# Histograms of a sort: half of the low-digit masks formed on ScalarE as sign steps

## The chip, the core and the metric

The kernel runs on one core of one Trainium2 chip. The metric is the device time of one execution in microseconds. A core has TensorE (PE, its weight loads listed apart as PEld), VectorE (DVE), ScalarE (ACT), GpSimd (POOL) and SyncE (SP), each with its own stream of instructions; they meet only through semaphores and transfers.

## The reference

Four graph layers over one graph of 6250 nodes and 100000 edges, 128 features each, with a residual and a layer norm after each. What matters here is what all four share:

```python
edge_index = jnp.stack([src, dst])
deg = jnp.maximum(jax.ops.segment_sum(jnp.ones(dst.shape, jnp.float32), dst, num_segments=6250), 1.0)
x = _layernorm(x + _L0_gnn_ref(x, edge_index, ...), axis=-1)    # attention, segment softmax by dst
x = _layernorm(x + _L1_gnn_ref(x, edge_index_t, ...), axis=-1)  # attention, sums by src
x = _layernorm(x + _L2_gnn_ref(x, edge_index, ...), axis=-1)    # 8-head attention, softmax by src
x = _layernorm(x + _L3_gnn_ref(x, ..., src, dst, edge_type_200), axis=-1)  # typed edge sums by dst, twice
```

Each layer gathers rows of one end of every edge and sums over the edges of the other end. The kernel therefore sorts the edges by `src` and by `dst` first, on the device, and each pass then works on sorted edges.

## The kernel before, in words

`build` runs its stages one behind the other, with a barrier at the end of each: `constants`, `load_weights`, `sort_edges`, then `load_step` and the passes over the edges (`attention_pass`, `edge_score_pass`, `sum_pass`) with a `node_step` behind each. The change lies in `sort_edges` alone.

`sort_edges` is a counting sort of both keys (`KEYS = (DST, SRC)`). The entries lie in 832 columns (`T`) of 128 partitions: 49 columns (`NT`) of one self entry per node, and 783 (`UT`) of edges and padding, in 98 steps (`US`) of `UG = 8` columns, the last of 7. A key has a low digit (its lowest 7 bits, `low`) and a high digit (the rest, 49 values, `high`).

The histogram counts the keys. For each key and step, VectorE makes eight one-hot masks of the low digit (L468, 128x128, fp16: does column c of `wide` equal this partition's digit?) and one instruction makes the eight one-hots of the high digit (`high_hots`, L459, 128x392). TensorE multiplies mask by one-hot, block by block (L265), and adds all 783 products of a key in PSUM (`ps_pre[k][:, 0]`): entry [c, n] is the number of edges with low digit c and high digit n. The masks have four buffers (`n % 4`); VectorE waits until `counted` shows the step three before as consumed. ScalarE's work ahead of this is to copy the transposed low digits (`low_rows`, L400); behind that it waits.

From the counts (L472, plus one for the self entry) TensorE forms prefix sums (L270, L271), VectorE the run starts `begin`, and `begin_i` (L485) releases GpSimd, which scatters the 49 columns of self entries (L665). At the same time VectorE makes one-hots of the self entries (`tile_at` L507, `slot_at` L511, 16 buffers) and TensorE sums them (L283), key after key. Then comes the ranking loop over the 196 steps (`units`), in which GpSimd scatters the sorted edges.

Of the kernel before, what the change touches and what calls it, by code (L numbers as in the profile page):

```python
# [15 lines left out]
F32 = mybir.dt.float32  # L16
# [4 lines left out]
ALU = mybir.AluOpType  # L21
ACT = mybir.ActivationFunctionType
AX = mybir.AxisListType

P = 128
N, E, D = 6250, 100000, 128
NT = -(-N // P)
# [6 lines left out]
POS = T * P  # L34
UT = T - NT
UG = 8
US = -(-UT // UG)
CODE = 8192
MID = float(POS // 2)
# [48 lines left out]
def wait_count(eng, sem, value):  # L88

    if value > 0:  # L90
        eng.wait_ge(sem, value)
# [35 lines left out]
def sort_edges(nc, c, src, dst, etype, lo_rows, sorted_dst, runs, etype_at):  # L127

    KEYS = (DST, SRC)
    with ExitStack() as st:  # L130
        kit = Kit(nc, st)
        ent = kit.sb("ent", [P, 3, T], I32)
        part = kit.sb("part", [P, 2, T], I32)
        low, high = kit.sb("low", [P, 2, T]), kit.sb("high", [P, 2, T])
# [3 lines left out]
        low_rows = kit.sb("low_rows", [TB, 2, NBLK, P], F16)  # L138
        wide = kit.sb("wide", [P, T], F16)
        tri16, ones16 = (kit.sb(n, [P, P], F16) for n in ("tri16", "ones16"))  # L140
        ident16 = c.ident16
        late16 = kit.sb("late16", [P, P], F16)
        lo = kit.sb("lo", [P, 4, UG, P], F16)
        hi = kit.sb("hi", [P, 4, UG, NT], F16)
        low_bc = kit.sb("low_bc", [P, 4, UG * P], F16)
        lo_t = kit.sb("lo_t", [P, 4, UG, P], F16)
        same = kit.sb("same", [P, 4, UG, P], F16)
        prefix = kit.sb("prefix", [P, 4, UG, NT], F16)
# [7 lines left out]
        tile_at = kit.sb("tile_at", [P, 16, T], F16)  # L156
# [12 lines left out]
        start = kit.sb("start", [TB, NBLK, 2, P])  # L169
# [4 lines left out]
        bank = [kit.ps(f"sort_ps{i}", [P, 512]) for i in range(8)]  # L174
        halves = lambda i: (bank[i][:, 0:T // 2], bank[i + 1][:, 0:T // 2])
        ps_same = [bank[i].rearrange("p (g e) -> p g e", g=4) for i in (0, 1)]
        ps_pre = [bank[2 + k][:, 0:UG * NT].rearrange("p (g n) -> p g n", g=UG) for k in (SRC, DST)]
        ps_base = bank[4][:, 0:UG * NT].rearrange("p (g n) -> p g n", g=UG)
        ps_sum = [bank[4 + k][:, 0:2 * NT].rearrange("p (g n) -> p g n", g=2) for k in (SRC, DST)]
        ps_lo = bank[5].bitcast(F16).rearrange("p (g e) -> p g e", g=UG)  # L180
        ps_out = halves(6)
        (filled, loaded, prep, made, turned, turn_copied, rows_out, onehot, counted, off, prefixed, begun, self_off,
         self_oh, self_mm, flag_ps, flagged, unflagged, derived_ps, derived, real_ps, started, run_out, pads_done,
         same_ps, same_done, perm_oh, perm_mm, back_in, back_ps, back_copied, code_done) = (
# [10 lines left out]
             "base_done", "pick_done", "place_done", "lo_ps", "lo_done"))  # L195
        mult_done, split_done, shaped = kit.sem("sort_mult_done"), kit.sem("sort_split_done"), kit.sem("sort_shaped")
        zeroed = kit.sem("sort_zeroed")
        *sent, self_sent = c.pool_dma[0:5]
        block = st.enter_context(nc.Block())

        def blocks(s):
            return range(min(UG, UT - s * UG))

        def col(s, g):
            return NT + s * UG + g
# [44 lines left out]
        def _(pe):  # L250
            pe.wait_ge(made, 2)
            for k in (SRC, DST):
                wait_count(pe, turn_copied, 2 * k)
                for h in range(2):
                    for i in range(4):
                        b = 4 * h + i
                        mm = pe.transpose(ps_same[h][0:TB, i], low[:, k, b * TB:(b + 1) * TB], c.ident[:])
                    mm.then_inc(turned, 1)

            for i, k in enumerate(KEYS):  # L260
                for s in range(US):
                    n = i * US + s
                    pe.wait_ge(onehot, n + 1)
                    for g in blocks(s):
                        mm = pe.matmul(ps_pre[k][:, 0], lo[:, n % 4, g], hi[:, n % 4, g],  # L265
                                       start=s == 0 and g == 0, stop=s == US - 1 and g == blocks(s)[-1])
                    mm.then_inc(counted, 1)
            for i, k in enumerate(KEYS):
                pe.wait_ge(off, i + 1)
                pe.matmul(ps_sum[k][:, 0], c.before[:], count[:, k], start=True, stop=True)  # L270
                pe.matmul(ps_sum[k][:, 1], c.ones[:], count[:, k], start=True, stop=True).then_inc(prefixed, 1)  # L271
# [3 lines left out]
            for k in KEYS:  # L275
                for i in range(NT):
                    n = self_no[k] + i
# [3 lines left out]
                    for h in range(2):  # L281
                        of = tile_at[:, n % 16, h * (T // 2):(h + 1) * (T // 2)]
                        mm = pe.matmul(flags[k][h], slot_at[:, n % 16], of, start=i == 0, stop=i == NT - 1)  # L283
                        if k == SRC:
                            mm = pe.matmul(ps_out[h], code_at[:, n % 16], of, start=i == 0, stop=False,
                                           skip_group_check=True)
                    mm.then_inc(self_mm, 1)

            for i, k in enumerate(KEYS):
# [3 lines left out]
                for h in range(2):  # L293
                    part_of = flag[:, k, h * (T // 2):(h + 1) * (T // 2)]
                    pe.matmul(halves(2)[h], tri16[:], part_of, start=True, stop=True)
                    mm = pe.matmul(halves(4)[h], ones16[:], part_of, start=True, stop=True)
                mm.then_inc(derived_ps, 1)
                pe.wait_ge(unflagged, 8 * i + 4)
                for h in range(2):
                    mm = pe.matmul(halves(2)[h], rest16[:], flag[:, k, h * (T // 2):(h + 1) * (T // 2)],  # L300
                                   start=True, stop=True)
# [4 lines left out]
                for b in range(NBLK):  # L306
                    mm = pe.transpose(ps_same[b // 4][0:TB, b % 4], real[:, k, b * TB:(b + 1) * TB], c.ident[:])
# [81 lines left out]
            for f in range(2):  # L389
                for b in range(NBLK):  # L390
                    mm = pe.transpose(bank[2 * f + b // 4][:, (b % 4) * P:(b % 4) * P + TB], back[:, b, :, f],
                                      c.ident[0:TB, 0:TB])
                mm.then_inc(back_ps, 1)

        @block.scalar
        def _(act):
            for k in (SRC, DST):
                for h in range(2):
                    act.wait_ge(turned, 2 * k + h + 1)
                    act.activation(low_rows[:, k, 4 * h:4 * h + 4], ps_same[h][0:TB], ACT.Copy)\  # L400
                       .then_inc(turn_copied, 1)
            flags = {DST: ps_out, SRC: halves(0)}
            for k in KEYS:
                act.wait_ge(self_mm, self_no[k] + NT)
                act.activation(flag[:, k, 0:T // 2], flags[k][0], ACT.Copy)
                act.activation(flag[:, k, T // 2:T], flags[k][1], ACT.Copy).then_inc(flagged, 1)

            def lane_hots(k, s):
                n = len(blocks(s))
                act.wait_ge(lo_ps[k], s + 1)  # L410
                wait_count(act, hist_done[k], s - 1)
                act.activation(lo[:, 2 * k + s % 2, 0:n], ps_lo[:, 0:n], ACT.Copy).then_inc(lo_done[k], 1)

            lane_hots(*units[0])
            for u, (k, s) in enumerate(units):
                b = 2 * k + s % 2
                for h in range(2):
                    act.wait_ge(same_ps, 2 * u + h + 1)
                    wait_count(act, base_done[k], s - 1)
                    act.activation(same[:, b, 4 * h:4 * h + 4], ps_same[h], ACT.Relu).then_inc(same_done, 1)  # L420
                    if h == 0:
                        act.wait_ge(hist_done[k], s + 1)
                        act.activation(prefix[:, b], ps_pre[k], ACT.Copy).then_inc(prefix_done[k], 1)
                if u + 1 < len(units):
                    lane_hots(*units[u + 1])
            act.wait_ge(perm_mm, UT)
            act.activation(code_out[:, 0:T // 2], ps_out[0], ACT.Copy)
            act.activation(code_out[:, T // 2:T], ps_out[1], ACT.Copy).then_inc(code_done, 1)
            for f in range(2):
                act.wait_ge(back_ps, f + 1)  # L430
                for h in range(2):
                    of = bank[2 * f + h].rearrange("p (b t) -> p b t", b=4)[:, :, 0:TB]
                    to = cols[:, f, h * (T // 2):(h + 1) * (T // 2)].rearrange("p (b t) -> p b t", b=4)
                    ins = act.activation(to, of, ACT.Copy)
                ins.then_inc(back_copied, 1)

        @block.vector
        def _(dve):
# [4 lines left out]
            dve.wait_ge(made, 1)  # L443
            dve.tensor_copy(low[:], part[:]).then_inc(made, 1)
            dve.wait_ge(made, 2)
            dve.tensor_single_scalar(part[:], ent[:, 0:2], 7, ALU.arith_shift_right).then_inc(made, 1)
            dve.wait_ge(made, 3)
            dve.tensor_copy(high[:], part[:]).then_inc(made, 1)
# [8 lines left out]
            def high_hots(k, s, b, sem):  # L457
                n, at = len(blocks(s)), col(s, 0)
                dve.tensor_tensor(hi[:, b, 0:n], replicate(high[:, k, at:at + n], 2, NT),  # L459
                                  replicate(wide[:, 0:NT], 1, n), ALU.is_equal).then_inc(sem, 1)  # L460

            for i, k in enumerate(KEYS):
                for s in range(US):
                    n = i * US + s
                    wait_count(dve, counted, n - 3)
                    for g in blocks(s):
                        at = col(s, g)
                        dve.tensor_single_scalar(lo[:, n % 4, g], wide[:, 0:P], low[:, k, at:at + 1], ALU.is_equal)  # L468
                    high_hots(k, s, n % 4, onehot)
            for i, k in enumerate(KEYS):  # L470
                dve.wait_ge(counted, (i + 1) * US)
                dve.tensor_single_scalar(count[:, k], ps_pre[k][:, 0], 1.0, ALU.add).then_inc(off, 1)  # L472
            n = 0
            for i, k in enumerate(KEYS):
# [28 lines left out]
            for k in KEYS:  # L503
                for i in range(NT):
                    n = self_no[k] + i
# [10 lines left out]
            for i, k in enumerate(KEYS):  # L516
# [32 lines left out]
                for h in range(2):  # L549
                    to, of = start[:, 4 * h:4 * h + 4], ps_same[h][0:TB]  # L550
                    dve.tensor_scalar(to[:, :, 0, :], of, BIG, BIG, ALU.mult, ALU.subtract)
                    ins = dve.tensor_scalar(to[:, :, 1, 0:P - 1], of[:, :, 1:P], BIG, BIG, ALU.mult, ALU.subtract)
# [1469 lines left out]
```

## Time and profile before

| What | us |
|---|---|
| median of 3 runs | 9526.43 (9507.42 to 9533.24) |
| the profiled execution | 9526.56 |
| its span in the trace | 9524.7 |
| busy in the span: PE / DVE / ACT / POOL | 4967.6 / 4567.2 / 1847.9 / 5395.4 |
| first histogram mask to last histogram product | 41.09 to 389.81 |

Busy time is the sum of the instructions' spans in the profile. A timeline row has the start and the length in microseconds, then engine, line, operation, tiles and how many in a row were merged (x8); in brackets it has how long the engine sat idle before it, and what released it. A group row has total busy time in us and the mean of one in ns.

### The profile page before, as it was taken

What the parts mean: (1) busy time and instruction counts of PE and PEld (TensorE: products, weight loads), DVE (VectorE), ACT (ScalarE), POOL (GpSimd) and SP (SyncE); (2) the same over time, 40 slices, a digit from 0 to 9 for tenths busy, and PEclk for the clock granted to TensorE, in tenths of its full rate; (3) what the DMA queues carried; (4) which work ended last, traced back from release to release, by engine and by line L of the source; (5) the groups of instructions that cost most, each with busy time, mean ns of one, the idle gap of its engine ahead of it and who ended that gap; (6) DMA issues with size and microseconds to landing.
All of it is one profiled execution on the core that took longest, in us unless ns stands there. A gap on an engine that the chain in (4) does not pass through costs nothing. (4 is left out here: it accounts for less than half of the span.)

```text
span 9524.7 us, 112649 instructions
## 1 busy us (share of the span) xinstructions
PE 4967.6 (52%) x32998; PEld 4032.9 (42%) x32998; DVE 4567.2 (48%) x15755; ACT 1847.9 (19%) x4001; POOL 5395.4 (57%) x5311
## 2 busy tenths in 40 slices
PE   2367777766666663566665454554334334433322
PEld 1144444444556663565563444444233333322221
DVE  8866666654666665233233565555444343211113
ACT  0023333322222223111112111111222222211100
POOL 0235555544666663666663676665566665566664
PEclk9878888887877776555556676667666667655555
DMA  0011111114555552455553666665244443233332
GB/s 17 1 34 35 35 34 35 35 28 129 145 142 144 143 143 56 104 117 116 116 118 103 179 193 180 185 183 152 77 136 139 137 135 118 74 93 92 93 91 72
DMA packets 1304018, 990.43 MB, mean 104 GB/s; under 512 B 287713, under 2 KB 1192995, under 8 KB 1303411
## 3 DMA queue, kind: packets, MB, share of 16 engines
q0 software_dynamic: 183088, 352.33, 15.1%
q1 hardware_dynamic: 700995, 378.63, 14.2%
q10 hardware_dynamic: 419328, 252.26, 10.0%
q8 instruction: 273, 4.47, 0.2%
q14 instruction: 334, 2.74, 0.1%
HBM read 613.75 MB, written 368.79 MB: 103 GB/s over the span
## 5 line engine op out<-in xcount | busy, mean ns | idle before, releaser
L938 POOL DMA_INDIRECT l_rows<-tab,by_src x1664 | 1712.9, 1029 | 1014.9 <-issue 471.5
L670 POOL DMA_INDIRECT sorted_dst<-pay,place_i x783 | 834.1, 1065 | 832.8 <-DVE place_i L618 616.8
L938 POOL DMA_INDIRECT l_rows<-tab,by_dst x832 | 914.9, 1100 | 556.8 <-issue 229.7
L938 POOL DMA_INDIRECT l3a_rows<-tab,by_dst x832 | 804.0, 966 | 450.2 <-issue 230.1
L938 POOL DMA_INDIRECT l3b_rows<-tab,by_dst x832 | 793.5, 954 | 432.1 <-issue 232.6
L1084 PE MATMUL l_ps_z<-l_win,l_sel_t 128*128 128x128 f32 x3328 | 775.0, 360 | 52.0 <-DMA l_win<-win 18.0
L1385 PE MATMUL l3b_ps_o<-l3b_rows,l3b_sel 128*128 128x128 f32 x1664 | 364.4, 398 | 836.3 <-DVE l3b_sel L1412 445.5
L1385 PEld LDWEIGHTS l3b_ps_o<-l3b_rows,l3b_sel 128*128 128x128 f32 x1664 | 325.5, 296 | 875.6 <-DVE l3b_sel L1412 461.0
L1412 DVE TENSOR_SCALAR l3b_sel<-iota,by_dst 128x128 f32<-128x128 f16 x832 | 183.4, 297 | 1015.1 <-DMA lo_rows<-low_rows 905.4
L1084 PEld LDWEIGHTS l_ps_z<-l_win,l_sel_t 128*128 128x128 f32 x3328 | 624.1, 256 | 72.8 <-issue 37.5
L1093 PE MATMUL l_ps_o<-l_val,l_sel 128*128 128x132 f32 (+1 forms) x3328 | 608.5, 342 | 0.0
L1409 DVE TENSOR_SCALAR l3a_kind<-iota,etype_at 128x256 f16<-128x256 f16 x832 | 252.0, 303 | 724.1 <-DMA l_win<-win 649.9
L1382 PE MATMUL l3a_ps_c<-l3a_kind,l3a_sel 128*128 128x256 f16 x832 | 190.7, 375 | 746.3 <-DVE l3a_sel L1412 649.4
L1093 PEld LDWEIGHTS l_ps_o<-l_val,l_sel 128*128 128x128 f32 x3328 | 573.8, 254 | 0.3
L1265 PE MATMUL l_ps_o<-l_rows,l_sel 128*128 128x132 f32 x1664 | 437.7, 444 | 233.7 <-issue 126.3
L1258 PE MATMUL l_ps_x<-l_win,l_sel_t 128*128 128x4 f32 x1664 | 365.5, 343 | 252.0 <-DVE l_e L1311 176.3
L1315 DVE TENSOR_SCALAR l_sel<-iota,by_src,l_weight 128x128 f32<-128x128 f16 x832 | 246.8, 355 | 519.8 <-ACT l_weight L1295 288.5
L1258 PEld LDWEIGHTS l_ps_x<-l_win,l_sel_t 128*128 128x128 f32 x1664 | 377.3, 332 | 273.4 <-DVE l_sel_t L1305 209.3
L1265 PEld LDWEIGHTS l_ps_o<-l_rows,l_sel 128*128 128x128 f32 x1664 | 383.0, 333 | 240.8 <-issue 144.1
L1127 ACT ACTIVATE l_sums<-l_ps_o 128x528 f32<-128x528 f32 (+1 forms) x416 | 256.8, 617 | 1174.5 <-remote 672.4
L1188 DVE TENSOR_TENSOR l_val<-l_rows,l_val 128x512 f32<-128x512 f32 x416 | 283.7, 682 | 368.9 <-ACT l_val L1122 300.8
L1074 PE MATMUL l_ps_p<-ident,l_weight 16*128 16x16 f32 (+1 forms) x416 | 109.2, 263 | 637.6 <-ACT l_weight L1133 323.3
(412 smaller groups left out, 12685.4 us busy)
## 6 DMA issues: line engine op xcount, KB each, us to landing
parts<-l_sums ACTq DMA_DIRECT2D x416, 264.0 KB
l_win<-win SPq DMA_DIRECT2D x1664, 64.0 KB
parts<-l3a_sums SPq DMA_DIRECT2D x208, 512.0 KB
l_row<-slot_rows ACTq DMA_DIRECT2D x624, 128.0 KB
parts<-l_sums ACTq DMA_DIRECT2D x208, 272.0 KB
parts<-l3b_sums SPq DMA_DIRECT2D x208, 256.0 KB
low_bc<-lo_rows SPq DMA_DIRECT2D x194, 256.0 KB
l_rows<-tab,by_src POOLq DMA_INDIRECT x1664
```

The lines of the kernel that those rows point to most:

```text
L670: pool.indirect_dma_start(sorted_dst, bass.IndirectOffsetOnAxis(ap=place_i[:, 4 * DST + s % 4, g:g + 1], axis=0), pay[:, col(s, g), :], No ...
L938: pool.indirect_dma_start(rows[:, q, g, :], None, table, bass.IndirectOffsetOnAxis(ap=index[:, k * G + g:k * G + g + 1], axis=0))\
L1084: mm = pe.matmul(ps_z[k % 2][:, g], sel_t[:, k % 2, g], win[:, b, g], start=True, stop=dot)
L1093: mm = pe.matmul(ps_o[j % 2][:, g // 2, g % 2 * w:(g % 2 + 1) * w], sel[:, j % 3, g], val[:, j % 2, g], start=True, stop=True)
L1127: act.activation(sums[:, j % OB].rearrange("p (i g) w -> p i (g w)", i=2), ps_o[j % 2][:, :, 0:2 * w], ACT.Copy).then_inc(sums_done, 1)
L1188: dve.tensor_tensor(val[:, j % 2, :, 0:D].rearrange("p g (h d) -> p g h d", h=heads), rows[:, j % RING, :, v0:].rearrange("p g (h d) -> p ...
L1258: mm = pe.matmul(ps_x[k % 2][:, g], sel_t[:, k % 2, g], win[:, b, g], start=True, stop=True)
L1265: mm = pe.matmul(ps_o[j % 2][:, g // 2, g % 2 * w:(g % 2 + 1) * w], sel[:, j % 2, g], rows[:, j % RING, g], start=True, stop=True)
L1315: return dve.tensor_scalar(sel[:, j % 2, g], c.iota16[:, 0:P], real_slot[:, at:at + 1], weight[:, j % 2, g:g + 1], ALU.is_equal, ALU.mult)
L1382: pe.matmul(ps_c[k % 2][:, g], sel16[:, k % 2, g], kind[:, k % 2, g], start=True, stop=True)
L1385: mm = pe.matmul(ps_o[k % 2][:, g], sel[:, k % 2, g], rows[:, k % RING, g], start=True, stop=True)
L1409: dve.tensor_single_scalar(kind[:, k % 2, g], c.iota16[:], types[:, at:at + 1], ALU.is_equal)
```

## The change

VectorE makes the first four low-digit masks of each step as before. For the other blocks (four, in the last step three) ScalarE writes `Sign(wide + above)` into the same buffer, where `above` = 0.5 - `low`: +1 where the column is at or above the digit, -1 below. TensorE adds the products of those blocks in a PSUM bank of their own for each key (`ps_step`). Once both keys are through, VectorE copies the two sums into `steps`, and TensorE multiplies them by `rises`, a matrix that takes half the difference of neighbouring rows (row 0: half the sum of the first and the last), and adds the result onto the counts of the plain masks. `above` lies in buffers of `tile_at`, which is used only later. `rises` is built on VectorE from the identity by three small instructions behind its last mask. The first product by `before` now comes after both products by `rises`.

```diff
+UD = UG // 2
...
+        rises = kit.sb("rises", [P, P])
+        steps = kit.sb("steps", [P, 2, NT])
...
+        above = tile_at[:, 0:4].bitcast(F32).rearrange("p (k h) t -> p k (h t)", k=2)
+        ps_step = [bank[6 + i][:, 0:NT] for i in range(2)]
...
                     pe.wait_ge(onehot, n + 1)
-                    for g in blocks(s):
-                        mm = pe.matmul(ps_pre[k][:, 0], lo[:, n % 4, g], hi[:, n % 4, g],
-                                       start=s == 0 and g == 0, stop=s == US - 1 and g == blocks(s)[-1])
+                    for g in blocks(s)[:UD]:
+                        pe.matmul(ps_pre[k][:, 0], lo[:, n % 4, g], hi[:, n % 4, g],
+                                  start=s == 0 and g == 0, stop=False)
+                    pe.wait_ge(stepped, n + 1)
+                    for g in blocks(s)[UD:]:
+                        mm = pe.matmul(ps_step[i], lo[:, n % 4, g], hi[:, n % 4, g],
+                                       start=s == 0 and g == UD, stop=s == US - 1 and g == blocks(s)[-1])
                     mm.then_inc(counted, 1)
+            pe.wait_ge(rises_done, 3)
+            for i, k in enumerate(KEYS):
+                pe.wait_ge(steps_in, i + 1)
+                pe.matmul(ps_pre[k][:, 0], rises[:], steps[:, i], start=False, stop=True).then_inc(steps_out, 1)
...
+            act.wait_ge(prep, 6)
+            act.wait_ge(above_done, 1)
+            for i, k in enumerate(KEYS):
+                for s in range(US):
+                    n = i * US + s
+                    wait_count(act, counted, n - 3)
+                    for g in blocks(s)[UD:]:
+                        at = col(s, g)
+                        ins = act.activation(lo[:, n % 4, g], wide[:, 0:P], ACT.Sign, bias=above[:, k, at:at + 1])
+                    ins.then_inc(stepped, 1)
...
             dve.wait_ge(made, 2)
+            dve.tensor_scalar(above[:], low[:], -1.0, 0.5, ALU.mult, ALU.add).then_inc(above_done, 1)
...
-                    for g in blocks(s):
+                    for g in blocks(s)[:UD]:
                         at = col(s, g)
                         dve.tensor_single_scalar(lo[:, n % 4, g], wide[:, 0:P], low[:, k, at:at + 1], ALU.is_equal)
                     high_hots(k, s, n % 4, onehot)
+            dve.tensor_single_scalar(rises[:], c.ident[:], 0.5, ALU.mult).then_inc(rises_done, 1)
+            dve.wait_ge(rises_done, 1)
+            dve.scalar_tensor_tensor(rises[:, 1:P], c.ident[:, 0:P - 1], -0.5, rises[:, 1:P], ALU.mult, ALU.add)\
+               .then_inc(rises_done, 1)
+            dve.scalar_tensor_tensor(rises[:, 0:1], c.ident[:, P - 1:P], 0.5, rises[:, 0:1], ALU.mult, ALU.add)\
+               .then_inc(rises_done, 1)
             for i, k in enumerate(KEYS):
                 dve.wait_ge(counted, (i + 1) * US)
+                dve.tensor_copy(steps[:, i], ps_step[i]).then_inc(steps_in, 1)
+            for i, k in enumerate(KEYS):
+                dve.wait_ge(steps_out, i + 1)
                 dve.tensor_single_scalar(count[:, k], ps_pre[k][:, 0], 1.0, ALU.add).then_inc(off, 1)
```

## Rows read from the trace of the kernel before

**Rows 1.** The page of the profile: its span and instructions.

```profile
span 9524.7 us, 112649 instructions
```

**Rows 2.** Windows: stretch, its length, busy of each engine, clock, DMA share, GB/s.

```profile
350.00:389.00 39.00, 11.33 (x176) 8.41 (x176) 39.00 (x199) 0.00 (x0) 0.00 (x0) 1.00 0.00 1
```

**Rows 3.** The waits up to 395 us: sum, times, longest (us).

```profile
POOL sorted_dst L665 <- DVE begin_i L485: 360.7, 1, 360.7
```

**Rows 4.** Groups from 40 to 390 us: busy us, mean ns, idle before.

```profile
L468 DVE TENSOR_SCALAR lo<-wide,low 128x128 f16<-128x128 f16 x1566 | 320.4, 521 | 0.0
```

**Rows 5.** The timeline where the histogram begins: start, length (us).

```profile
36.95 1.03 DVE L446 TENSOR_SCALAR part<-ent 128x1664 int32<-128x1664 int32 x1
...
41.09 1.39 DVE L468 TENSOR_SCALAR lo<-wide,low 128x128 f16<-128x128 f16 x8
41.59 0.60 ACT L400 ACTIVATE low_rows<-sort_ps 104x512 f16<-104x512 f32 x1 [0.26 <-PE sort_ps L257]
42.39 0.56 DVE L459 TENSOR_TENSOR hi<-high,wide 128x392 f16<-128x392 f32 x1
42.87 1.39 DVE L468 TENSOR_SCALAR lo<-wide,low 128x128 f16<-128x128 f16 x8
...
43.01 0.52 PE L265 MATMUL sort_ps<-hi,lo 128*128 128x49 f16 x8 [1.45 <-DVE hi L459]
```

**Rows 6.** The timeline where the histogram ends.

```profile
387.77 0.52 PE L265 MATMUL sort_ps<-hi,lo 128*128 128x49 f16 x8 [1.26 <-DVE hi L459]
388.22 1.05 DVE L459 TENSOR_TENSOR hi<-high,wide 128x343 f16<-128x343 f32 x1
...
389.34 0.47 PE L265 MATMUL sort_ps<-hi,lo 128*128 128x49 f16 x7 [1.05 <-DVE hi L459]
...
389.85 0.21 DVE L472 TENSOR_SCALAR count<-sort_ps 128x49 f32<-128x49 f32 x1 [0.45 <-PE sort_ps L265]
...
392.26 1.18 POOL L665 DMA_INDIRECT sorted_dst<-pay,begin_i  x1 [360.70 <-DVE begin_i L485]
```

**Rows 7.** ScalarE's groups by form, whole kernel: busy us, mean ns.

```profile
L1133 ACT ACTIVATE l_weight<-l_diff 32x128 f32<-32x128 f32 x208 | 61.0, 293 | 38.1 <-issue 27.2 <-DVE l_diff L1184 10.9
...
L1699 ACT ACTIVATE n_gat_b<-n_gat_a,n_gat_shift,n_gat_std 128x128 f32<-128x128 f32 x49 | 19.6, 481 | 2.5 <-DVE n_gat_shift L1880 2.5
...
L1679 ACT ACTIVATE n_dot_self_l<-n_dot_pa,has_in 128x128 f32<-128x128 f32 x49 | 17.8, 363 | 0.0
...
L1678 ACT ACTIVATE n_dot_tab<-n_dot_pa 128x128 f32<-128x128 f32 x49 | 13.6, 277 | 62.7 <-DMA parts<-l_sums 26.8 <-DVE own L1902 18.4 <-PE n_dot_pa L1628 13.3
...
L1693 ACT ACT_TABLE_LOAD x10 | 12.8, 1283 | 5.0 <-PEq L1211 4.9
...
L1705 ACT ACTIVATE n_gat_a<-n_gat_b 128x896 f32<-128x896 f32 x7 | 6.6, 950 | 16.8 <-DVE n_gat_b L1887 13.7 <-issue 3.1
...
L1693 ACT ACTIVATE n_gat_std<-n_gat_moments,eps 128x7 f32<-128x7 f32 x14 | 3.7, 296 | 34.7 <-DVE n_gat_moments L1789 34.7
```

**Rows 8.** The timeline of ScalarE in the first node step.

```profile
3732.92 0.49 ACT L1693 ACTIVATE n_gat_std<-n_gat_moments,eps 128x7 f32<-128x7 f32 x2
3733.69 2.80 ACT L1699 ACTIVATE n_gat_b<-n_gat_a,n_gat_shift,n_gat_std 128x128 f32<-128x128 f32 x7 [0.28 <-DVE n_gat_shift L1880]
```

**Rows 9.** The timeline of the self one-hots behind the histogram.

```profile
394.77 0.44 DVE L507 TENSOR_SCALAR tile_at<-wide,self_at 128x832 f16<-128x832 f16 x1
...
415.36 0.46 DVE L507 TENSOR_SCALAR tile_at<-wide,self_at 128x832 f16<-128x832 f16 x1
...
424.17 0.44 DVE L507 TENSOR_SCALAR tile_at<-wide,self_at 128x832 f16<-128x832 f16 x1 [4.91 <-remote]
...
429.77 0.44 DVE L507 TENSOR_SCALAR tile_at<-wide,self_at 128x832 f16<-128x832 f16 x1 [5.00 <-remote]
...
453.80 0.97 POOL L665 DMA_INDIRECT sorted_dst<-pay,begin_i  x1 [0.30 <-issue]
...
464.40 0.43 DVE L507 TENSOR_SCALAR tile_at<-wide,self_at 128x832 f16<-128x832 f16 x1
```

More of the change, by code:

```diff
@@ L197, in sort_edges @@
         zeroed = kit.sem("sort_zeroed")
+        stepped, steps_in, steps_out, rises_done, above_done = (
+            kit.sem(f"sort_{n}") for n in ("stepped", "steps_in", "steps_out", "rises_done", "above_done"))
         *sent, self_sent = c.pool_dma[0:5]
```

## The prediction, made before the changed kernel ran

> **What bounds the kernel now.** I read the page first, for the size of things: a span of 9524.7 us on one core [rows 1]. The profiled execution as a whole took 9526.56 us, which is 0.13 us above the median of the three timed runs (9526.43), so a sum made against the profile can be read as a median. The three runs spread over 26 us (0.27%); a difference under about 0.3% cannot be told from no change.
>
> The change touches only the histogram loop of the sort, so I asked for that stretch next. The windows show VectorE busy without a gap while ScalarE does nothing at all and TensorE is busy for 29% [rows 2]. The waits say who depends on it: GpSimd's first scatter waits 360.7 us for `begin_i` [rows 3], and `begin_i` needs the counts of the histogram. Nothing else is under way in that time. The histogram lies on the path with its whole length, and VectorE sets its pace.
>
> The groups give 1566 low-digit masks [rows 4]. The mean duration there (521 ns) isn't a price: the ends drift while the starts keep a steady step, so I price by starts. Eight masks lie between 41.09 and 42.39, which is 0.1625 us each, and the high digits take 42.39 to 42.87, 0.48 us [rows 5]. TensorE's groups start at 43.01 (the first) and 387.77 (the 195th): 344.76 us over 194 steps, 1.777 us each [rows 5, 6]. The eight matmuls of a group span 0.52 us, so TensorE follows with room to spare.
>
> **The change, part by part.** There are 98 groups a key, 97 of eight blocks and one of seven. VectorE keeps four masks of each group: 784 x 0.1625 + 196 x 0.477 = 220.9 us instead of some 348. (0.477 is the step of 1.777 less eight masks.)
>
> ScalarE gets 97 x 4 + 3 = 391 signs a key, 782 in all, each 128x128 from SBUF to SBUF with a per-partition bias. No row shows exactly this form, so I bound its start-to-start step from three sides.
> - From a short one with the same bias: the Sqrt on 7 columns takes 0.296 us alone [rows 7], and two in a row span 0.49 [rows 8], so a step is 0.194. The slope per column from 128 to 896 columns is (950 - 293) / 768 = 0.855 ns [rows 7]. 0.194 + 121 x 0.855 ns = 0.297.
> - From the form with bias and scale pointers, 128x128 in SBUF: seven span 2.80 us with a last one of 0.48, so a step is (2.80 - 0.48) / 6 = 0.387 [rows 7, 8]. One pointer less is 363 - 277 = 86 ns less [rows 7]: 0.301.
> - From the form without any pointer, 293 ns alone [rows 7]: plus 86 for the bias, less the overlap of 481 - 387 = 94 that the second form shows: 0.285.
>
> I take 0.295, the middle of the three. Four signs then cost 1.18 us, VectorE's half 4 x 0.1625 + 0.477 = 1.127: ScalarE becomes the engine that sets the step, by a narrow margin. 782 x 0.295 = 230.7 us.
>
> Start: ScalarE's last copy of `low_rows` starts at 41.59 and lasts 0.60 [rows 5]; with the overlap the first sign starts near 42.10. The bias tile `above` is one more VectorE pass over 128x1664 ahead of the histogram, as long as its neighbours, 1.03 us [rows 5]. It is done near 38, long before ScalarE is free, and moves VectorE's first mask from 41.09 to 42.15. That costs nothing, since VectorE ends some 10 us of work before ScalarE; if VectorE set the pace it would cost its 1.06.
>
> End: last sign done at 42.10 + 230.7 + 0.09 = 272.9. TensorE starts some 0.14 later and has three matmuls left, 0.3 us: the last count is in PSUM at 273.35. Before, it was there at 389.34 + 0.47 = 389.81 [rows 6]. That is 116.5 us earlier.
>
> Tail: the counts now go through a copy of the sign sums (0.21, as L472 [rows 6]), a handover to TensorE, and a 49-column fp32 product, before the add of one. The three small operations that build `rises` are covered by VectorE's lead over ScalarE, which the four buffers allow to be up to three groups, some 3.5 us. Uncovered they would cost about 0.6. The way from the add at 389.85 to GpSimd's scatter at 392.26 is 2.4 us over two handovers and some eight short operations [rows 6]; the new part is about a copy, a product and a handover, which I put at 1.0 us, between 0.5 and 1.5. TensorE's extra waits (`stepped` in the middle of a group) hold up nothing but the matmuls behind them, and those are behind the same signs anyway; the next group's masks come early.
>
> A function that isn't in the table loaded costs one load of 1.28 us [rows 7]. Copy runs ahead of the signs and Copy and Relu behind, so the bounds are 0 and 2.6; I take 0.
>
> Sum: 9526.56 - 116.5 + 1.0 = 9411.1 us, 1.2% less.
>
> The Trainium skill, page ScalarE: Activation LUTs, section Rules for kernel authors, speaks against the change: it wants cheap elementwise work on VectorE, and has about 0.3 us to be budgeted for every ACTIVATE with a pointer bias plus 0.83 ns an element. That would be an estimate of 0.406 us a sign, 318 us in all, and a total near 9499. The section What ACT_TABLE_LOAD costs of the same page says that neighbours overlap by about 93 ns; the seven in 2.80 us [rows 8] show this overlap (94 ns), so the budget counts it twice over for signs in a row.
>
> **The rivals.**
> 1. *VectorE remains the pace setter.* If a sign takes 0.282 us or less, ScalarE needs no more than VectorE's 220.9 us, 9.8 less than forecast: 9401. The lowest of my three bounds comes near this.
> 2. *Signs with one pointer don't overlap.* Each then costs its whole duration, 293 + 86 = 0.379 us [rows 7]: 296.4 us, 65.7 more than forecast, 9477. For it: the overlap is read at another function and another form. Against: two forms show it, one with just a bias pointer [rows 8]. This is also how the page's budget rule would act here.
> 3. *Slower than before.* The gain is gone when a sign takes (389.81 - 0.44 - 1.0 - 42.10) / 782 = 0.443 us. It needs Sign with fp16 on both sides to be as long as the two-pointer form alone, 0.481 [rows 7], and not to overlap: 782 x 0.481 = 376.1 us, 145.4 more than forecast, 9556. Every start-to-start row speaks against it.
> 4. *The slow stretch behind the histogram doesn't come back in the same length.* The self one-hots of the first key start at 394.77 and the second key's at 464.40 [rows 9]. The first 33 tiles come in 20.6 us, 0.624 each; then VectorE makes one per 5.60 us (424.17 to 429.77) for most of the time up to GpSimd's last self scatter at 453.80. No row says why. If this hangs on the time since GpSimd began, it simply moves forward with everything. If it hangs on where the program stands, it may go: 49 x 0.624 = 30.6 instead of 69.6 us, 39 less, 9372. Or it may hold from the first tile to the last scatter: 59.0 / 5.60 = 10.5 tiles, and the remaining 38.5 at 0.624: 83 instead of 69.6 us, 9424.
> 5. *It doesn't do what it says*: the stage behind waits on something else. Against it, rows 2 and 3: no other engine and no transfer is under way in the stretch. I leave this with almost nothing.
>
> **How the numbers follow.** Forecast 0.62 (9411, own range 9398 to 9424: the bounds 0.285 and 0.301 give 9403 and 9416, the tail and loads some 2 more, and runs scatter by 13 to either side). Rival 1: 0.10. Rival 2: 0.08. Rival 3: 0.03. Rival 4: 0.07 for the stretch gone, 0.08 for longer. Rival 5: 0.02. The range 9372 to 9440 takes the forecast, rival 1, the longer stretch and the upper half of the vanished one, somewhat over 8 in 10; 9477 is left out. Faster by over 0.3% (below 9498): all but rivals 3 and 5, 0.95. Within 0.3%: 0.02. Slower: 0.03.
>
> **What would show it.** In the changed profile: signs starting 0.295 us apart, ScalarE without a gap from 42 to 273, VectorE with short waits for `counted` in each group; groups of TensorE 1.18 us apart; the first self scatter near 276.5 instead of 392.26; then the same stages, all 115 us earlier. I am wrong if the signs start over 0.32 apart, if ScalarE waits for TensorE at each group's start, or if the time from the first self scatter to the second key's one-hots isn't again some 72 us.

## The result: 9383.25 us where 9411 was forecast

| | before | after |
|---|---|---|
| median of 10 runs, us | 9509.42 (9461.92 to 9576.21) | 9383.25 (9346.13 to 9413.79) |
| ratio of after to before | | 0.9855 (95%: 0.9826 to 0.9884) |
| profiled execution, us | 9526.56 | 9423.08 |

The changed kernel is 1.45% faster, 126 us between the medians. The forecast was 115.5 us. The time lies in the stated range (9372 to 9440), but outside the range of the forecast's own case (9398 to 9424). Ten runs also show what three had not: the unchanged kernel spreads over 114 us, not 26, and its median is 17 us lower than the one I started from. Of all the runs below one counts as a slow one and is left out of its ratio, the slowest of `high16` (9451.84 us).

**The histogram.** The groups up to 300 us first (busy us, mean ns, idle before), which answer to [rows 4]:

```profile
span 9421.3 us, 112670 instructions
```

```profile
L425 ACT ACTIVATE lo<-wide,tile_at 128x128 f16<-128x128 f16 x782 | 228.4, 386 | 0.0
L494 DVE TENSOR_SCALAR lo<-wide,low 128x128 f16<-128x128 f16 x784 | 148.8, 269 | 0.0
...
L276 PE MATMUL sort_ps<-hi,lo 128*128 128x49 f16 x782 | 68.1, 219 | 118.1 <-ACT lo L425 117.8
L272 PE MATMUL sort_ps<-hi,lo 128*128 128x49 f16 x784 | 67.2, 218 | 7.5 <-DVE hi L485 7.2
```

TensorE now waits 117.8 us for the signs and 7.2 for VectorE's one-hots: ScalarE sets the pace, with no idle time. The timeline where it begins answers to [rows 5]:

```profile
36.90 1.03 DVE L471 TENSOR_SCALAR tile_at<-low 128x1664 f32<-128x1664 f32 x1
...
41.96 0.74 DVE L494 TENSOR_SCALAR lo<-wide,low 128x128 f16<-128x128 f16 x4
42.03 8.27 ACT L425 ACTIVATE lo<-wide,tile_at 128x128 f16<-128x128 f16 x28
42.62 0.56 DVE L485 TENSOR_TENSOR hi<-high,wide 128x392 f16<-128x392 f32 x1
```

28 signs in 8.27 us with a last one of 0.386 make a step of (8.27 - 0.386) / 27 = 0.292 us. Where it ends answers to [rows 6]:

```profile
267.68 2.72 ACT L425 ACTIVATE lo<-wide,tile_at 128x128 f16<-128x128 f16 x9
...
270.46 0.31 PE L276 MATMUL sort_ps<-hi,lo 128*128 128x49 f16 x3 [0.36 <-ACT lo L425]
270.59 1.14 PE L282 MATMUL sort_ps<-steps,rises 128*128 128x49 f32 x4
270.81 0.21 DVE L504 COPY steps<-sort_ps 128x49 f32<-128x49 f32 x1 [2.52 <-PE sort_ps L276]
271.27 0.21 DVE L507 TENSOR_SCALAR count<-sort_ps 128x49 f32<-128x49 f32 x1 [0.25 <-PE sort_ps L282]
...
274.17 1.18 POOL L700 DMA_INDIRECT sorted_dst<-pay,begin_i  x1 [242.61 <-DVE begin_i L520]
```

The last sum is done at 270.46 + 0.31 = 270.77 us, where 273.35 was forecast. From there to the first self scatter it takes 3.40 us, against 2.45 before (389.81 to 392.26): the copy of the sums and the difference product cost 0.95 us. The first scatter comes 118.1 us earlier.

**The stretch behind it** came back as it was, moved by 118 us. The one-hots of the second key start at 346.34 instead of 464.40 us, and the step of 5.60 us is there again, as in [rows 9]:

```profile
297.29 0.46 DVE L542 TENSOR_SCALAR tile_at<-wide,self_at 128x832 f16<-128x832 f16 x1
300.53 0.49 DVE L542 TENSOR_SCALAR tile_at<-wide,self_at 128x832 f16<-128x832 f16 x1 [2.61 <-PE sort_ps L298]
306.13 0.44 DVE L542 TENSOR_SCALAR tile_at<-wide,self_at 128x832 f16<-128x832 f16 x1 [4.95 <-issue]
311.73 0.44 DVE L542 TENSOR_SCALAR tile_at<-wide,self_at 128x832 f16<-128x832 f16 x1 [5.00 <-issue]
...
335.74 0.97 POOL L700 DMA_INDIRECT sorted_dst<-pay,begin_i  x1 [0.30 <-issue]
...
346.34 0.43 DVE L542 TENSOR_SCALAR tile_at<-wide,self_at 128x832 f16<-128x832 f16 x1
```

**Where the two profiles part.** They differ by only 103.4 us in their spans although the scatter came 118.1 earlier. I took the length of each stage from the first instruction of its function to the first of the next. One stage stands out, `load_step`, which the change doesn't touch: 78.2 us before, 106.6 after, so 28.4 longer. The stages behind it were 19 us shorter (7305.8 and 7286.6), and the ranking loop 5 longer. The windows show why (stretch, length, busy PE, PEld, DVE, ACT, POOL, granted clock, DMA share, GB/s); first a stretch of the kernel before, then one of the kernel after:

```profile
2180.00:2195.00 15.00, 14.28 (x60) 7.48 (x59) 0.00 (x0) 7.72 (x20) 0.00 (x0) 1.00 0.48 131
```

```profile
2082.00:2097.00 15.00, 14.95 (x35) 7.03 (x35) 0.00 (x0) 4.53 (x11) 0.00 (x0) 0.50 0.39 106
```

TensorE is the busy engine here. In one profile it was granted its full clock, 2.4 GHz, from 2170 us on, in the other it kept 1.2 GHz through the whole stage, in which it was busy for 95.7 of 107 us. The same product (L869 before, L904 after) took 475 ns a matmul in the one, 715 in the other:

```profile
L869 PE MATMUL load_po<-w,load_xt 128*128 128x256 f32 x98 | 38.2, 475 | 0.0
```

```profile
L904 PE MATMUL load_po<-w,load_xt 128*128 128x256 f32 x98 | 59.9, 715 | 0.0
```

### The profile page after: what moved, and what is told of

Its sections match the earlier page's. It is cut to its first block and busy times, and to the rows that moved or that the text cites. A ratio compares the mean times of both kernels' runs of the same rounds, so it can differ in the third digit from the quotient of the medians.

```text
span 9421.3 us, 112670 instructions
## 1 busy us (share of the span) xinstructions
PE 4966.4 (53%) x33002; PEld 4024.1 (43%) x33002; DVE 4451.8 (47%) x14979; ACT 2078.2 (22%) x4783; POOL 5427.6 (58%) x5311
## 5 line engine op out<-in xcount | busy, mean ns | idle before, releaser
L973 POOL DMA_INDIRECT l_rows<-tab,by_src x1664 | 1739.3, 1045 | 959.4 <-issue 473.6
L1417 PEld LDWEIGHTS l3a_ps_c<-l3a_kind,l3a_sel 128*128 128x128 f16 x832 | 92.4, 127 | 806.2 <-DVE l3a_sel L1447 667.1
```

Of the source, the lines that this page charges most:

```text
L973: pool.indirect_dma_start(rows[:, q, g, :], None, table, bass.IndirectOffsetOnAxis(ap=index[:, k * G + g:k * G + g + 1], axis=0))\
L1417: pe.matmul(ps_c[k % 2][:, g], sel16[:, k % 2, g], kind[:, k % 2, g], start=True, stop=True)
```

## The experiments

The kernels ran in four sets; those of one set share a chip and its runs of the kernel before. The chips differ: the kernel before had medians of 9392, 9501, 9385 and 9500 us in the four sets (the first and the third on the same chip). So ratios are compared, and of the traces times from the start of the span.

**1. The same two kernels again.** No edit.

> The changed kernel, unaltered. Theory A (the histogram alone is shorter, by 118 us up to the first self scatter, and the rest of the difference between medians is scatter of the later stages): ratio to the kernel before 0.9876, give or take 0.003; in its profile the first self scatter lies at 274.2 us again, and the stage load_step, which took 78 us in the profile before and 107 in the profile after, takes either. Rival B (a later stage gains or loses by the change too): ratio at or below 0.985 with later stages shorter than in any profile of the kernel before, or load_step at about 107 us again in every profile of a changed kernel.

Measured: 9277.29 us, ratio 0.9874 (0.9851 to 0.9898), first self scatter at 274.07 us, `load_step` 77.7 us.

> The kernel before, unaltered, timed against itself. Theory A: ratio 1.000 within its interval, which says what a single comparison of this kernel can tell; the first self scatter at 392.3 us; load_step at 78 to 107 us. Rival B: load_step at 78 us again, and only there.

Measured: 9396.56 us, ratio 0.9996 (0.9978 to 1.0014), first self scatter at 391.83 us, `load_step` 106.6 us. The two lengths of `load_step` have changed places between the kernels. Theory A holds, and rival B is out in both its forms: the interval of the ratio lies above 0.985. Behind `load_step` the four kernels of this set took 7162 us (the changed one), 7170 (the one before), 7189 and 7182 (the two of number 2), so nothing there follows the change.

**2. Another split of the masks.**

```diff
-UD = UG // 2
+UD = UG // 2 + 1        (five_masks)
+UD = UG // 2 - 1        (three_masks)
```

> The changed kernel with five masks of each step on VectorE and three signs on ScalarE (UD = 5). Theory: the step is the longer of the two engines' work, VectorE's 5 x 0.1625 + 0.477 = 1.29 us against ScalarE's 3 x 0.292. VectorE works 980 x 0.1625 + 196 x 0.477 = 252.8 us from 41.96 on, so the first self scatter comes near 298.5 us, 24 us later than in the changed kernel (274.2). Rival (handovers between three engines set the step): about as early as in the changed kernel.

Measured: 9295.68 us, ratio 0.9887 (0.9856 to 0.9917). The wait of GpSimd for `begin_i`:

```profile
POOL sorted_dst L700 <- DVE begin_i L520: 267.9, 1, 267.9
...
ACT lo L425 <- PE sort_ps L276: 57.2, 187, 0.6
```

The first scatter came at 299.34 us (forecast 298.5), and now ScalarE waits, for buffers.

> The changed kernel with three masks of each step on VectorE and five signs on ScalarE (UD = 3). Theory: ScalarE works 978 x 0.292 = 285.6 us from 42.03 on, the first self scatter comes near 331.5 us, 57 us later than in the changed kernel. Rival (a sign has a fixed handover per step in it): less than 57 us later.

Measured: 9328.0 us, ratio 0.9936 (0.9911 to 0.996). First scatter at 331.45 us (forecast 331.5). Its waits:

```profile
PE sort_ps L276 <- ACT lo L425: 184.1, 196, 1.0
DVE lo L494 <- PE sort_ps L276: 75.9, 186, 0.5
```

Both sizes come out of the same two prices within 1 us. The step is the longer of the two engines' shares; handovers add nothing that shows.

**3. The price of a sign by itself.** In the kernel before, 600 activations that nobody reads, beside the histogram.

```diff
+            for n in range(150):
+                wait_count(act, scr, n - 3)
+                for g in range(4):
+                    to, of = scratch[:, n % 4, g], wide[:, 0:P]
...
+                        ins = act.activation(to, of, ACT.Sign, bias=low[:, 0, 4 * n + g:4 * n + g + 1])
...
+                        ins = act.activation(to, of, ACT.Sign)
...
+                        ins = act.activation(to, of, ACT.Copy)
```

> The kernel before, with 600 idle-time activations of ScalarE on 128x128 fp16 into a scratch tile beside the histogram: 200 Sign with a bias from a tile, 200 Sign without, 200 Copy, in groups of four with a wait on the group three before, as in the changed kernel. From the rows before: 0.292, 0.2 and 0.2 us from start to start. If reading the same tile from ScalarE disturbs VectorE, its masks take more than 0.1625 us in this stretch; theory: they don't, and the first self scatter stays at 392 us.

The groups of that run:

```profile
L410 ACT ACTIVATE scratch<-wide,low 128x128 f16<-128x128 f16 x200 | 58.5, 385 | 0.0
L412 ACT ACTIVATE scratch<-wide 128x128 f16<-128x128 f16 x200 | 39.9, 292 | 0.0
L414 ACT ACTIVATE scratch<-wide 128x128 f16<-128x128 f16 x200 | 39.9, 292 | 0.0
```

ScalarE had no idle time, so busy time by count is the step: 0.292 us with the bias tile, 0.200 without, and Copy costs what Sign does. The bias pointer costs 92 to 93 ns, which was put at 86. The first self scatter stayed at 392.20 us: ScalarE reading the same tile doesn't slow VectorE. (The whole took 9500.32 us, a single run.)

**4. High digits in fp16.**

```diff
-        low, high = kit.sb("low", [P, 2, T]), kit.sb("high", [P, 2, T])
+        low, high = kit.sb("low", [P, 2, T]), kit.sb("high", [P, 2, T], F16)
```

> The changed kernel, with the high digits kept as fp16 instead of fp32, so that both operands of the high one-hots (392 columns, 0.477 us from start to start) are 16 bits wide. If the instruction runs faster on them, VectorE's part falls towards 4 x 0.1625 + 0.27 = 0.92 us a step, but ScalarE's 1.168 still sets the step, so the first self scatter stays at 274 us; in the ranking loop VectorE isn't the bound either. Theory: same as the changed kernel within 0.3%, with ScalarE without a gap. Rival (VectorE and ScalarE are coupled through TensorE, and a faster VectorE helps): first self scatter several us earlier.

Measured: four runs from 9307.56 to 9451.84 us, ratio 0.9895 (0.9839 to 0.9951), too wide for the 0.3% of the forecast; first scatter at 274.35 us. The instruction is no faster on two 16-bit operands (start of VectorE's timeline there):

```profile
42.78 0.56 DVE L485 TENSOR_TENSOR hi<-high,wide 128x392 f16<-128x392 f16 x1
43.26 0.74 DVE L494 TENSOR_SCALAR lo<-wide,low 128x128 f16<-128x128 f16 x4
```

0.48 us from start to start, as with fp32. So this run doesn't test what a faster VectorE would do.

**5. A third engine.** Two of the eight blocks on GpSimd, as plain masks.

```diff
-UD = UG // 2
+UD, UP = 3, 5
...
+                    for g in blocks(s)[UD:UP]:
+                        at = col(s, g)
+                        ins = pool.tensor_single_scalar(lo[:, n % 4, g], wide[:, 0:P], low[:, k, at:at + 1],
+                                                        ALU.is_equal)
+                    ins.then_inc(pooled, 1)
```

> The changed kernel, with the eight blocks of a step shared by three engines: three masks on VectorE, two on GpSimd, three signs on ScalarE. Theory (engines are independent, the step is the longest share): VectorE 3 x 0.1625 + 0.477 = 0.965 us, ScalarE 0.876, GpSimd up to 0.48 a mask; the first self scatter near 42 + 196 x 0.965 + 4 = 235 us, 39 us earlier than in the changed kernel. Rival (GpSimd is slow at this, or it and VectorE hold each other up in SBUF): the step is longer than 1.17 us and the scatter later than 274 us.

Measured: 9367.41 us, ratio 0.9977 (0.9957 to 0.9997), first self scatter at 356.15 us. The rival was right:

```profile
L709 POOL TENSOR_SCALAR lo<-wide,low 128x128 f16<-128x128 f16 x391 | 312.6, 818 | 0.0
```

A mask took 0.8 us on GpSimd, five times VectorE's 0.1625. The forecast holds only up to 0.48, and no row gave GpSimd's price. The starts lie 0.58 to 1.09 us apart for nine masks in ten, with VectorE at work beside it. So this run doesn't tell a slow GpSimd from one that VectorE holds up; but the shortest step, 0.58, is above 0.48 too.

**6. What makes the stretch behind the histogram slow.** Four kernels, each the changed one with GpSimd's 49 self scatters handled in another way. First, counted on four semaphores:

```diff
-                                        pay[:, i, :], None).then_inc(self_sent, 16)
+                                        pay[:, i, :], None).then_inc(self_sent[i % 4], 16)
```

> The changed kernel, with the 49 self scatters of GpSimd counted on four semaphores in turn (13 landings each) instead of one. The slow stretch of the self one-hots (one tile per 5.60 us from about 24 us after the first scatter until after the last) begins about when the sixteenth scatter has landed, when the one semaphore passes 256. Theory S1 (the one semaphore's value or its traffic is what slows the others): the stretch is gone, the second key's one-hots start near 308 us instead of 346, and the kernel is some 38 us faster than the changed one. Theory S2 (it is the scatters as such, by the time since they began): no difference, 346 us.

Measured: 9375.51 us, ratio 0.9867 (0.9821 to 0.9914). The stretch is there unchanged (second key at 346.89 us), and S1 falls:

```profile
302.71 0.44 DVE L543 TENSOR_SCALAR tile_at<-wide,self_at 128x832 f16<-128x832 f16 x1 [4.30 <-PE sort_ps L299]
308.31 0.44 DVE L543 TENSOR_SCALAR tile_at<-wide,self_at 128x832 f16<-128x832 f16 x1 [4.82 <-PE sort_ps L299]
```

Then held back:

```diff
             pool.wait_ge(made, 8)
+            pool.wait_ge(self_oh, 2 * NT)
```

> The changed kernel, with GpSimd's self scatters held back until the self one-hots of both keys are made. Theory S2 (scatters slow the handovers of VectorE and TensorE): the one-hots of both keys run undisturbed and end near 343 us instead of 381; the scatters then run from 343 to 405, and the slow stretch, if it hangs on time since their start, begins near 367 in the derived values behind. The first ranking scatter comes between 380 and 418; gain 0 to 38 us. Theory S3 (the stretch hangs on the place in the programs of VectorE and TensorE, not on GpSimd): the second key's one-hots start at 346 us again.

Measured: 9366.48 us, ratio 0.9863 (0.9832 to 0.9894). The last tile came at 336.1 us instead of 381.4: without scatters beside them both keys' one-hots run through, and S3 falls. But the way from there to the first ranking scatter took 74.4 us instead of 36.9. The scatters now ran there (337.83 to 402.94), and VectorE's waits grew some 25 us into them, the longest to 32.36 us, which ended behind the last scatter:

```profile
336.10 0.44 DVE L542 TENSOR_SCALAR tile_at<-wide,self_at 128x832 f16<-128x832 f16 x1
...
408.85 0.57 DVE L633 TENSOR_TENSOR picked<-sort_ps,hi 128x392 f32<-128x392 f32 x1 [32.36 <-remote]
410.49 0.96 POOL L706 DMA_INDIRECT sorted_dst<-pay,place_i  x1 [6.59 <-DVE place_i L653]
```

Then spread over the ranking loop:

```diff
+                if s % 2 == 0:
+                    i = s // 2
+                    pool.indirect_dma_start(sorted_dst, bass.IndirectOffsetOnAxis(ap=begin_i[:, DST, i:i + 1], axis=0),
+                                            pay[:, i, :], None).then_inc(self_sent, 16)
```

> The changed kernel, with GpSimd's 49 self scatters taken out of the stretch behind the histogram: one goes behind the ranking scatters of every other step, where GpSimd works 10.2 of some 14.6 us a step. Theory S2 (a long run of scatters slows the handovers between VectorE and TensorE): no slow stretch, the one-hots of both keys take some 60 us instead of 105, the derived values behind them take 37 us as in the changed kernel (74 when the scatters ran there), and the first ranking scatter comes near 373 us instead of 418: some 45 us faster than the changed kernel, ratio near 0.983 to the kernel before. Rival: the extra scatters fill GpSimd in the ranking loop and give it back there, up to 49 x 1.27 = 62 us.

Measured: 9300.33 us, ratio 0.9907 (0.9882 to 0.9932), against 0.9874 for the changed kernel.

```profile
371.37 1.18 POOL L702 DMA_INDIRECT sorted_dst<-pay,place_i  x1 [339.92 <-DVE place_i L653]
```

The first ranking scatter came at 371.37 us, as forecast (373). And the rival came true, and by more than its 62 us: from first to last ranking scatter it took 1674 us, against 1559 to 1600 in the fifteen other profiles, so 74 us or more were given back. TensorE's mean granted clock in this loop was 0.80, against 0.82 to 0.85 in the others; whether the extra scatters alone made the loop longer is not shown. The last arrangement is in number 8.

**7. Dense work for the clock in `load_step`.**

```diff
+            for i in range(28):
+                pe.matmul(po[0], c.ident16[:], c.iota16[:], start=True, stop=True)
             for j in range(BATCHES):
                 pe.wait_ge(x_in[j], 32 if j == BATCHES - 1 else 16)
```

> The changed kernel, with 28 dense fp16 matmuls of 256 columns, whose result nobody reads, ahead of TensorE's loop in load_step. In six profiles so far this stage took 78 us (granted clock rising to 1.00 on the way) or 107 (0.50 throughout), whichever the kernel. Theory (whether the clock rises there is chance, and dense work tips it): the stage takes about 80 us with the clock at 1.00 from its first third on; the medians move by less than 0.2%. Rival: it stays at 0.50 in spite of them, and takes 112.

Measured: 9257.33 us, ratio 0.9847 (0.9815 to 0.9878), `load_step` 77.2 us. The window of its middle:

```profile
2045.00:2060.00 15.00, 14.27 (x62) 7.76 (x62) 0.00 (x0) 7.73 (x20) 0.00 (x0) 1.00 0.45 122
```

> The changed kernel with the dense matmuls in load_step once more. Theory: load_step at 77 us in every profile, ratio 0.986 give or take 0.002. Rival: the clock rises by chance there too, and this profile shows 107 or more.

Measured: 9394.13 us, ratio 0.9873 (0.9832 to 0.9914), `load_step` 78.3 us. The three profiles with the dense matmuls (the third is number 8) show 77 to 78 us. But seven of the other thirteen do too; four show 107 and two 88. Three out of three would happen by chance about once in six, (7/13)^3. That the matmuls tip the clock is not shown.

**8. Batches with pauses, and the changed kernel for the third time.**

```diff
             for i in range(NT):
+                if i in (16, 32):
+                    pool.wait_ge(self_oh, 50 if i == 16 else 2 * NT)
```

> The changed kernel with the dense matmuls in load_step, and with GpSimd's self scatters in three batches: 16 at once, 16 when 50 self one-hots are made, 17 when all 98 are. Theory (the slow stretch begins some 22 us into a run of scatters, and a pause resets that): no slow stretch, the one-hots end near 338 us, the last batch runs from there to 360, the first ranking scatter comes near 372 us, and the ranking loop keeps its 1560 to 1600: 40 us less than with the dense matmuls alone. Rival (the count of scatters is what matters, or the pause is too short): the one-hots still hit steps of 5.60 us, and the first ranking scatter comes after 390.

Measured: 9342.84 us, ratio 0.9832 (0.9777 to 0.9886). No slow stretch: the last tile came at 340.35 us, and the ranking loop kept its length (1585 us).

```profile
293.67 0.97 POOL L702 DMA_INDIRECT sorted_dst<-pay,begin_i  x1 [0.30 <-issue]
306.34 0.97 POOL L702 DMA_INDIRECT sorted_dst<-pay,begin_i  x1 [11.69 <-DVE slot_at L546]
...
340.35 0.47 DVE L542 TENSOR_SCALAR tile_at<-wide,self_at 128x832 f16<-128x832 f16 x1
...
375.54 0.96 POOL L707 DMA_INDIRECT sorted_dst<-pay,place_i  x1 [10.06 <-DVE place_i L653]
```

> The changed kernel unaltered, for the third time, on the same chip as the one with dense matmuls. Theory: ratio 0.9876 to the kernel before, 0.1 to 0.2% slower than with the dense matmuls. Rival (the change gives more than the 118 us of the histogram): 0.985 or less.

Measured: 9396.82 us, ratio 0.9884 (0.9836 to 0.9931), first ranking scatter at 417.36 us, `load_step` 87.6 us. By the trace the batches bring the first ranking scatter 42 us forward (375.54 against 417.36). The medians of the two are 54 us apart in this set, though the intervals of the ratios overlap. It has the lowest ratio of all the versions that ran, and by the timeline it is better than both kernels; by the measured times that isn't shown.

## Where the prediction missed, and what it had right

- *The base of the sum, 9526.56 us, and "runs scatter by 13 to either side".* This is the step that failed. I took one profiled execution, which lay at the median of three runs (9526.43), as the first term of the sum, and the kernel's scatter from the same three. Ten runs have a median of 9509.42 and span 9462 to 9576. Of the 28 us between forecast and result, 17 are this term (9526.43 less 9509.42), 3 the histogram, and 8 are left: the difference between medians is 126 us, the trace's is 118. These 8 lie within what was measured, since the interval of the ratio is 28 us to either side. Moved by the 17 us, the forecast's own range would be 9381 to 9407 and hold the result.
- *The range 9372 to 9440.* That it holds the result is in part luck. Its lower end was there for rival 1 and for a slow stretch that goes, and neither happened.
- *How large the gain is.* Weighted by their intervals, the three comparisons of the two kernels give 0.9869 (0.9852 to 0.9886), 118 us of 9509 are 0.9876, and the forecast's 115.5 are 0.9879. All are the same within what was measured.
- *What the scatter is made of.* `load_step` took 78, 88 or 107 us, whichever kernel ran, at a mean granted clock of 0.79, 0.68 or 0.50 (without dense matmuls). The ranking loop took 1559 to 1600 us, at mean clocks of 0.82 to 0.85. These two stages alone can move a run by 70 us, and the stages behind them differ by up to 53 us between profiles of one set (7221 and 7274). The profile before had `load_step` at its shortest and the longest stages behind it, so a sum against one profiled execution inherits its luck, good and bad.
- *ScalarE sets the step at 0.295 us a sign.* Right: 0.292, and five and three masks in its place gave what the same prices say. The full-duration rival (0.379) is out: a sign lasts 0.386 us, and the next one starts after 0.292. Rival 1 was near: VectorE's share of 220.9 us stands against 228.4 on ScalarE.
- *The Trainium skill on the price of a sign.* The Trainium skill, ScalarE: Activation LUTs, section Rules for kernel authors, gives a budget of about 0.3 us plus 0.83 ns an element for an ACTIVATE with a pointer bias; that is an estimate of 0.406 us here, and signs in a row took 0.292. The section What ACT_TABLE_LOAD costs of the same page of the Trainium skill gives about 93 ns for a pointer operand, and the scratch run agrees (0.292 against 0.200).
- *Start, `above`, tail.* First sign forecast at 42.10, measured 42.03; `above` 1.03 us and hidden; tail forecast at 1.0, measured 0.95; no table load between Copy and Sign. The sum of these steps was 115.5 us up to the first scatter, the trace has 118.1. The 0.003 us a sign, 782 times, are 2.3 of the 2.6 us. (By its own sum the first self scatter belongs at 276.8 us, not at the 276.5 written.)
- *VectorE with short waits for `counted` in each group.* Not seen: its group rows show no idle time. The wait shows in the starts only, 1.17 us a step where its own work is 1.13, and for ScalarE in `five_masks`.
- *The slow stretch comes back in the same length.* Right, 72.2 us from the first scatter to the second key in both profiles. The reading behind it was rival 4's first, that the stretch hangs on when GpSimd began; experiments 6 and 8 agree with it.

What stays open: how a run of scatters slows the handovers between VectorE and TensorE. It isn't one semaphore's count, nor the place in the program. The runs show that it begins some 23 us into an unbroken run (the last tile at the old pace starts at 297.29 us, the first scatter at 274.17), and not in the two runs of 16 that ran beside the one-hots. Since the scatters come 1.27 us apart, these runs don't tell the time since the first one from the number of them, some 18 by then.

## What to carry to other kernels

When a stage is a chain of equal steps with the engines independent, price each engine's share by start-to-start steps and take the longer; a per-partition operand costs 0.09 us on ScalarE here, which makes the instruction half as long again. Before giving a likeliest range, ask which later stages take different times in different executions, and take the base from more than three runs: three didn't show the spread here. And look at the stage behind the one you shorten: its slow stretch was worth a third of this change (42 of 118 us).

## What the runs showed of the hardware

- A Sign, or a Copy, of 128x128 fp16 from SBUF to SBUF takes 0.200 us from start to start on ScalarE, and a Sign with a bias tile 0.292; a plain mask takes 0.1625 us on VectorE, and on GpSimd, beside a working VectorE, 0.8 on average.
- A comparison of 128x392 with two fp16 operands, both read in repeated patterns, takes 0.48 us on VectorE, no less than with one operand in fp32.
- While GpSimd issued 49 indirect scatters one behind the other, 1.27 us apart, VectorE and TensorE went over to one handover per 5.60 us after about 23 us; with 12.7 and 13.3 us from the last scatter of one batch of 16 to the first of the next they did not.
- TensorE kept 1.2 GHz through a stage of 107 us in which it was busy for 95.7, and in the profile of the kernel before it rose to 2.4 GHz some 30 us into the same stage.
